# A four-layer graph network with a state-space scan on one core: setup in parts, loops and stage borders re-ordered

## The chip, the core and the metric

The kernel runs on one core of a Trainium2 chip. The time is the device time of one execution in microseconds. TensorE (PE), VectorE (DVE), ScalarE (ACT), GpSimd (POOL) and the DMA queue of SyncE (SP) are programmed separately and meet at semaphores.

## The reference, cut to what is computed

```python
# x (4096, 128), adj (4096, 4096) of zeros and ones with the diagonal set
def L0(x, h0, a, temp, adj):                       # attention
    e = leaky_relu(x @ a[:128] + (x @ a[128:]).T, 0.2)
    U = softmax(where(adj > 0, e, -9e15), axis=1)
    rowsum = sum(U * 0.5 * U, axis=1)
    xi = x * rowsum[:, None]; prop = U @ x; coe = sigmoid(temp)
    feat = coe[2] * (prop - xi) + (1 - coe[2]) * (x + prop - xi)
    feat = sign(feat) * where(abs(feat) > 1e-6, abs(feat) - 1e-6, 0)
    odd = feat - coe[3] * (U @ feat)
    even = (U @ feat) + odd * rowsum[:, None]
    return coe[1] * even + (1 - coe[1]) * (coe[0] * odd + (1 - coe[0]) * h0)
def L1(x): a = adj + I; d = rsqrt(a.sum(1)); return (d * a * d.T) @ (x @ W) + b
def L2(x):
    h = layernorm(relu(adj @ x @ gcn_w + gcn_b)) * ln_g + ln_b
    return mamba(h)       # conv of 4, silu, softplus, scan over 4096 rows,
                          # 256 channels x 16 states, gate, projection
def L3(x): return where(adj < 1, exp(-(1/adj - 1)**2 / 0.5), 0) @ (x @ W + B)
for L in (L0, L1, L2, L3): x = layernorm(x + L(x))
```

For an adjacency of zeros and ones L3 adds nothing. The kernel counts entries that are neither 0 nor 1 and runs a general path only where it finds one.

## The kernel before, in words

A tile is 128 rows of the adjacency: there are NT = 32. Each stage walks over them, and each engine has its own loop, built by `tiles` (two or four steps unrolled in a hardware loop).

**Setup.** One DMA loads x (2 MB), one the attention vector `acol`, sixteen more the weights, and two the first adjacency tiles. PE transposes x (L1039), computes both scores as rows (L1044) and again as columns by 64 products of two columns (L1048). DVE reduces x to its extremes (L1344, L1345), builds the taps of the convolution (L1349), and takes the columns (L1354). A POOL all-reduce gives the maximum over partitions. ACT computes exponentials and one root (L1235 to L1239). DVE then compares scores in groups, `compare` (L1413, four parts of eight), and builds the first value rows (`firstlow`, L1403), of which ACT made the high half (L1248).

**Stage A** (attention). PE transposes a tile (L1069), ACT copies it out as bytes (`mT`, L1267), DVE makes the masks `s1T` (AND with the comparisons, L1438) and `s2T` (XOR, L1447), PE multiplies both with value rows (L1083, L1092) in one group of PSUM. ACT reads half of the result (`ta`, L1259), DVE the rest (`sums`, L1464 to L1471, the last read being L1469, with L1472 signalling the bank free), and after every second tile `pair` (L1481 to L1494) makes `feat`. ACT splits `feat` in high halves (L1272, L1273), DVE makes the low ones (`low`, L1500). A DVE step runs: a part of the next group's compare; the AND; in even steps four lows; sums of the tile two back; the XOR; pair in odd steps. Masks are stored to memory for later stages.

**Stage B** multiplies the stored masks with `y1b` and `y2b` (L1111, L1118), DVE does XOR (L1580), an adjacency check (`check`, L1538), the tail and a normalisation (`norm`: L1542, L1544, root on ACT L1281, L1546, L1547), PE turns and projects (L1136, L1142, bank 5 of PSUM), and ACT and DVE write the halves for stage C (`lowpart`, L1590, L1591). Before B's first product DVE works a chain of small operations (L1514 to L1529) and then masks tile 0.

**Stages C and D** multiply the mask with `y` (L1159) and normalise. Within D, whole blocks of the scan's preparation for chunk 0 (PE L369, ACT, DVE L569 to L580) are placed after given steps by the tables PE_D, ACT_D, DVE_D and SYNC_D.

**The scans.** 4096 rows are 4 chunks of 1024. Each chunk has PER = 32 scan steps (2 halves of channels x 16 states): ACT makes the decay in PSUM (L510), POOL the input `dBu` (L560), DVE scans (L602), copies the last state (L593), reads out against C (`readout`, L596), and PE sums readouts in PSUM (L425). DVE's `readout(i-1)` follows scan i; the readout of the last step of a stretch (steps 0 to 7, then 8 to 31, EARLY = 8) follows at once. Work on the next chunk is placed after given steps (PE_AHEAD, ACT_AHEAD, DVE_AHEAD). At the end of a chunk come the gate (`gated`, L588), the projection (L437), the addition (L618), statistics (L621, L625), the root (L523), `nb` (L630), scaling (L531) and the store (L536); for chunks 0 to 2 these run after steps 1, 5, 6 and 7 of the next.

Between D and the scans a POOL all-reduce (L1214) gathers the count of the check, and DVE writes a flag.

## Time and profile before

| | |
|---|---|
| runs of the kernel before | 1551.47, 1543.91, 1546.07 us, median 1546.07 |
| the profiled execution | 1551.71 us, its span 1549.9 us |
| TensorE busy, VectorE busy | 82%, 79% of the span |
| ScalarE, GpSimd busy | 39%, 31% |
| setup, to the first product of tile 1 | 0 to 90.6 us |
| stage A | 90.6 to 397.0 |
| stage B | to 659 |
| stage C | to 804 |
| stage D | to 986 |
| scans | 996 to 1530, with about 140 us to a chunk |
| the end | to 1549.9 |

A row of a timeline gives the start, the length, the engine and line, the operation with its output and input, how many such instructions it holds, and in brackets the idle time of the engine before it with what ended it. `<-DVEq L1472` names the instruction queue of VectorE at line 1472.

### The profile page before, as it was taken

How to read it: one execution, taken by the hardware profiler on the slowest of the kernel's cores; microseconds unless marked ns; L12 is line 12 of the kernel's file. 1: busy time of each engine (PE TensorE's matmuls, PEld its weight loads, DVE VectorE, ACT ScalarE, POOL GpSimd, SP SyncE). 2: the span in 40 equal slices, each digit the busy share in tenths (PEclk: the TensorE clock that was granted, in tenths of full speed). 3: DMA queues.
4: the chain of work that ended last, by engine and by line, in shares of the span. 5: the costliest groups of instructions: out<-in, count | busy, mean ns of one | idle time of the engine just before them, and what ended most of it. 6: DMA issues, size and time to landing. Idle time of an engine off the chain costs nothing. (4 is left out here: it accounts for less than half of the span.)

```text
span 1549.9 us, 27836 instructions
## 1 busy us (share of the span) xinstructions
PE 1269.7 (82%) x8498; PEld 888.2 (57%) x8498; DVE 1224.4 (79%) x2309; ACT 610.8 (39%) x966; POOL 474.2 (31%) x274
## 2 busy tenths in 40 slices
PE   6289888899799999989989987488768787977663
PEld 4278777788688888868867665233333233323222
DVE  3888888885788888767766456699899899989995
ACT  3734444555111111122222455347536634662432
POOL 0000000000462111110000000377666866676782
PEclk8599999999899999989999999799989988999898
DMA  6279888886578888757767356388666857676791
GB/s 210 91 273 326 316 314 314 315 311 259 211 270 288 286 288 291 252 200 244 247 206 243 141 186 246 116 275 272 237 223 242 302 201 248 245 260 233 269 297 60
DMA packets 97373, 379.99 MB, mean 245 GB/s; under 512 B 12186, under 2 KB 21154, under 8 KB 89122
## 3 DMA queue, kind: packets, MB, share of 16 engines
q1 hardware_dynamic: 93156, 377.24, 70.2%
q10 hardware_dynamic: 4160, 2.10, 0.5%
q8 instruction: 22, 0.36, 0.1%
q14 instruction: 35, 0.29, 0.1%
HBM read 343.09 MB, written 36.21 MB: 245 GB/s over the span
## 5 line engine op out<-in xcount | busy, mean ns | idle before, releaser
L560 POOL TENSOR_TENSOR s2T<-feat,adjt 128x1024 f32<-128x1024 f32 x128 | 381.9, 2986 | 152.9 <-DVE state L593 118.3
L425 PE MATMUL PS<-mT,idf 128*128 128x512 f32 x512 | 265.4, 651 | 109.5 <-DVE mT L596 109.4
L602 DVE TENSOR_TENSOR_SCAN y<-PS,state,s2T 128x1024 f32<-128x1024 f32 x128 | 298.7, 2338 | 31.4 <-ACT PS L510 22.2
L425 PEld LDWEIGHTS PS<-mT,idf 128*128 128x128 f32 x512 | 97.0, 203 | 268.8 <-DVE mT L596 177.1
L510 ACT ACTIVATE PS<-y2b,Aneg 128x1024 f32 (+1 forms) x128 | 142.0, 1116 | 168.9 <-DVE y L602 167.5
L596 DVE TENSOR_TENSOR mT<-y,adjt 128x1024 f32<-128x1024 f32 x128 | 180.6, 1412 | 3.7 <-PE PS L425 3.7
L1083 PE MATMUL PS<-y,s1T 128*128 128x262 f16 x1024 | 133.4, 278 | 52.3 <-DVEq L1472 26.0
L1538 DVE SCALAR_TENSOR_TENSOR adjt<-adjt 128x1024 f32<-128x1024 f32 (+1 forms) x96 | 154.1, 1605 | 11.4 <-DVE xn L1547 6.6
L1281 ACT ACTIVATE rstd<-mv,sc 128x1 f32<-128x1 f32 x96 | 28.3, 295 | 309.6 <-DVE mv L1544 309.6
L1267 ACT ACTIVATE mT<-PS 128x1024 fp8e4<-128x1024 bf16 x128 | 123.8, 1020 | 40.2 <-PE PS L1069 39.9
L1083 PEld LDWEIGHTS PS<-y,s1T 128*128 128x128 fp8e4 x1024 | 96.5, 99 | 68.9 <-issue 54.2
L1159 PE MATMUL PS<-y,s1T 128*128 128x256 f16 x1024 | 127.0, 287 | 0.0
L1092 PE MATMUL PS<-y,s2T 128*128 128x262 f16 x1024 | 122.0, 275 | 4.1 <-DVE y L1403 4.1
L1118 PE MATMUL PS<-y2b,s2T 128*128 128x256 f16 x1024 | 119.8, 276 | 5.9 <-DVE s2T L1580 5.9
L1111 PE MATMUL PS<-y1b,s1T 128*128 128x256 f16 x1024 | 117.6, 273 | 4.1 <-DVE y2b L1500 4.1
L1185 POOL TENSOR_TENSOR feat<-feat,k 128x1024 f32<-128x1024 f32 x4 | 7.7, 1917 | 367.9 <-DVEq L1530 367.9
L1159 PEld LDWEIGHTS PS<-y,s1T 128*128 128x128 fp8e4 x1024 | 105.4, 103 | 16.7 <-issue 0.3
L1118 PEld LDWEIGHTS PS<-y2b,s2T 128*128 128x128 fp8e4 x1024 | 101.6, 99 | 19.0 <-issue 6.4
L1092 PEld LDWEIGHTS PS<-y,s2T 128*128 128x128 fp8e4 x1024 | 99.6, 98 | 21.5 <-DVE y L1403 5.2
L1111 PEld LDWEIGHTS PS<-y1b,s1T 128*128 128x128 fp8e4 x1024 | 99.2, 98 | 16.6 <-DVE y2b L1500 4.4
L1159 PE MATMUL PS<-y,mT 128*128 128x256 f16 x912 | 105.3, 274 | 2.2 <-DVE y L1591 2.2
L1159 PEld LDWEIGHTS PS<-y,mT 128*128 128x128 fp8e4 x912 | 88.7, 98 | 13.6 <-issue 2.9
(213 smaller groups left out, 1668.0 us busy)
## 6 DMA issues: line engine op xcount, KB each, us to landing
adjt<-scratch_bc SPq DMA_DIRECT2D x256, 512.0 KB, 4.6
adjt<-in_adj_dram SPq DMA_DIRECT2D x32, 2048.0 KB, 8.4
adjt<-in_adj_dram SPq DMA_DIRECT2D x32, 1024.0 KB, 5.1
mT<-scratch_mT SPq DMA_DIRECT2D x64, 512.0 KB, 4.8
adjt<-in_adj_dram SPq DMA_DIRECT2D x64, 512.0 KB, 4.9
scratch_mT<-mT SPq DMA_DIRECT2D x32, 512.0 KB, 7.5
scratch_s1T<-s1T SPq DMA_DIRECT2D x32, 512.0 KB, 6.3
s1T<-scratch_s1T SPq DMA_DIRECT2D x32, 512.0 KB, 3.5
```

The costliest lines, as they stand in the source:

```text
L425: ins = p.matmul(PS[:, sums_at(h) + b, :], idf[:], hC[i % NHC][:, b * BANK:(b + 1) * BANK], start=False, stop=(n == DS - 1))
L510: s.activation(decay(i), half(dt4, a, h), ACT.Exp, scale=Aneg[:, h, n:n + 1]).then_inc(S["m_dA"], 1)
L560: g.tensor_tensor(dBu[:, i % 2, :], half(dtu4, a, h), BC[:, i % NB, 0, :], ALU.mult).then_inc(S["m_dBu"], 1)
L596: v.tensor_tensor(hC[i % NHC], hh[:, i % 4, :], BC[:, i % NB, 1, :], ALU.mult).then_inc(S["m_hC"], 1)
L602: v.tensor_tensor_scan(hh[:, i % 4, :], decay(i), dBu[:, i % 2, :], state[:, i:i + 1], ALU.mult, ALU.add).then_inc(S["m_h"], 1)
L1083: p.matmul(PS[:, 2 * op, 0:2 * COLS], s1T[:, op, j * P:(j + 1) * P], y1[:, j, :], start=(j == 0), stop=(j == NT - 1))
L1092: ins = p.matmul(PS[:, 2 * op + 1, 0:2 * COLS], s2T[:, op, j * P:(j + 1) * P], y2[:, j, :], start=(j == 0), stop=(j == NT - 1))
L1111: p.matmul(PS[:, 2 * par, 0:2 * D], s1T[:, par, j * P:(j + 1) * P], y1b[:, j, :], start=(j == 0), stop=(j == NT - 1))
L1118: ins = p.matmul(PS[:, 2 * par + 1, 0:2 * D], s2T[:, par, j * P:(j + 1) * P], y2b[:, j, :], start=(j == 0), stop=(j == NT - 1))
L1159: ins = p.matmul(PS[:, par % 2, 0:2 * D], masks4[par][:, j * P:(j + 1) * P], y[:, j, 0:2 * D], start=(j == 0), stop=(j == NT - 1))
L1267: s.activation(mT[:, par, g * 1024:(g + 1) * 1024], PS[:, 4 + g, :].bitcast(BF16), ACT.Copy, saturate=False).then_inc(S["a_adjE"], 1)
L1538: v.scalar_tensor_tensor(out=a, in0=a, scalar=0.0, in1=a, op0=ALU.is_gt, op1=ALU.not_equal, accum_out=cnt[:, "bcd".index(st), bass.ds(it, ...
```

## The change

**Setup.** `acol` is loaded as two rows and transposed by PE. x comes in four DMAs, each with its semaphore; W1 and Wg come next, then adjacency tile 0, the weights, and tile 1. PE takes transposes and scores in turn (banks g % 3 and 4 + b % 4). The columns come from 32 transposes of the score rows. The first two groups of f1 are broadcast by a product with a replicated vector and copied by ACT, in place of a DMA round trip. DVE reduces x part by part. The taps and the first compare stand behind the exponents' inputs, the other compares ahead of the value columns.

**Stage A.** DVE's step is now: in odd steps four lows; a part of the compare; sums; the AND; the XOR; pair. ACT's high halves of `feat` come in even steps behind the copies, a step later.

**Stage B and its start.** The masks of tile 0 come ahead of the chain of small operations. `norm` takes a function `meanwhile` that runs between the statistics and the wait for the root. In B and C it is the low half of an earlier tile, in D the check of the next. The projections take banks 5 and 6 in turn.

**Stage D.** The tables are timed anew, the last step stands outside the loop, and PE, waiting for DVE's count, gathers it by a product with ones in place of the all-reduce.

**The scans.** Chunk 0 is written out ahead of the loop. The readout of the last step of a stretch follows the next stretch's first scan. The first DVE block for the next chunk follows step 30 in place of 29. Scaling and store of a chunk move from step 7 of the next to steps 8, 9 and 10. `nb` is made by eight tensor_scalars in place of one scalar_tensor_tensor. The last chunk's end runs by halves of 512 rows from the last readout to two output DMAs.

Several semaphores are merged (`z_ta`, `z_var`, `z_std`, `chk_adj`, `cd_ldM`).

```diff
@@ tables
-        DVE_AHEAD = {29: [0]}
+        DVE_AHEAD = {30: [0]}
-        PE_D = {10: range(16), 12: range(16, 20), 14: range(20, 22), 16: range(22, 24)}
-        ACT_D = {10: range(2), 12: range(2, 4), 14: [4], 16: [5, 6], 18: [7, 8], 20: [9, 10], 22: [11, 12]}
-        DVE_D = {24: [0], 26: [1], 28: [2, 3]}
-        SYNC_D = {18: [0], 26: [1]}
+        PE_D = {6: (*range(4), *range(8, 12)), 10: (*range(4, 8), *range(12, 16)), 13: range(16, 20), 16: range(20, 22), 18: range(22, 24)}
+        ACT_D = {11: [0, 1], 14: [2, 3], 17: [4], 19: [5, 6], 20: [7, 8], 21: [9, 10], 22: [11, 12]}
+        DVE_D = {24: [0], 25: [1], 26: [2], 27: [3]}
+        SYNC_D = {21: [0], 28: [1]}
@@ scans, vector
-                    if i > lo:
-                        readout(i - 1)
+                    if i > 0 or not (isinstance(a, int) and a == 0):
+                        readout(c, i - 1)
...
-                readout(hi - 1)
...
-                    v.scalar_tensor_tensor(out=nb8[:], in0=mv8[:, :, 0], scalar=-1.0, in1=rstd8[:], op0=ALU.mult, op1=ALU.mult).then_inc(S["m_r"], 1)
+                    for t in range(TPC):
+                        ins = v.tensor_scalar(nb8[:, t:t + 1], mv8[:, t, 0:1], rstd8[:, t:t + 1], -1.0, ALU.mult, ALU.mult)
+                    ins.then_inc(S["m_r"], 1)
@@ scans, scalar
-                    early({1: lambda: ahead(14, c + 1, a + 1), 7: lambda: (root(), scaled())})
+                    early({1: lambda: ahead(14, c + 1, a + 1), 7: lambda: root(c)})
+            def behind(c, a):
+                return {8: lambda: scaled(c, a, 0, TPC // 2), 9: lambda: scaled(c, a, TPC // 2, TPC), 10: lambda: store(c, a)}
@@ last chunk, vector
+                    for b, got in enumerate((S["e_hC"], S["m_hC"])):
+                        v.tensor_tensor(hC[i % NHC][:, cols[b]], hh[:, i % 4, cols[b]], BC[:, i % NB, 1, cols[b]], ALU.mult).then_inc(got, 1)
...
+                    for b, (due, got) in enumerate((((S["e_yo"], e), S["e_var"]), ((S["m_yo"], c + (CR["m_yo"] + 1)), S["m_var"]))):
@@ setup, sync
-            q.dma_start(xs[:, :, :], A["x"].rearrange("(t p) d -> p t d", p=P)).then_inc(S["s_x"], 16)
-            q.dma_start(acol[:], A["L0_gnn_a"].rearrange("(k d) o -> d (k o)", k=2)).then_inc(S["s_x"], 16)
+            q.dma_start(xTt[0:2, 0, :], A["L0_gnn_a"].rearrange("(k d) o -> k (d o)", k=2)).then_inc(S["s_a"], 16)
+            for k in range(4):
+                q.dma_start(xs[:, 8 * k:8 * k + 8, :], x_rows[:, 8 * k:8 * k + 8, :]).then_inc(S[f"s_x{k}"], 16)
@@ setup, tensor
-            for t in range(NT):
-                ins = p.matmul(PS[:, 0, 2 * t:2 * t + 2], xT[:, t * P:(t + 1) * P], acol[:], start=True, stop=True)
+            for g in range(2):
+                p.matmul(PS[:, 1 + g, :], a2rep[:], xT[:, g * BANK:(g + 1) * BANK], start=True, stop=True).then_inc(S["s_tr0"], 1)
...
+                    ins = p.transpose(PS[:, 0, 2 * t:2 * t + 2], f2row[0:2, t * P:(t + 1) * P], idf[0:2, 0:2])
@@ setup, vector
+            compare(0, 0)
             v.wait_ge(S["s_exd"], 1)
...
+            for part in range(1, 4):
+                compare(0, part)
+            v.wait_ge(S["s_exd"], 2)
@@ stage A, scalar
-                if par == 1 and (static is None or static >= 3):
-                    s.wait_ge(S["a_feat"], it - 1)
-                    for k in (3, 2):
+                if par == 0 and (static is None or static >= 4):
+                    s.wait_ge(S["a_feat"], it - 2)
+                    for k in (4, 3):
@@ stage A, vector
+                if par == 1 and (static is None or static >= 5):
+                    for o in (5, 4):
+                        low(it - o)
...
                     compare(1 - g, q)
+                if static is None or 2 <= static < NT + 2:
+                    sums(it, par, static, it - 2)
                 if static is None or static < NT:
                     v.wait_ge(S["a_adjE"], 4 * (it + 1))
...
                     v.tensor_tensor(blocks(s1w, par), blocks(mw, par), overw[g][:, :, q * 32:(q + 1) * 32], ALU.bitwise_and).then_inc(S["a_s1"], 1)
-                if par == 0 and (static is None or static >= 4):
-                    v.wait_ge(S["a_feat"], it - 2)
-                    for o in (4, 3):
-                        low(it - o)
-                if static is None or 2 <= static < NT + 2:
-                    sums(it, par, static, it - 2)
@@ norm, vector
+                v.bn_aggr(mv[:], bn6[:]).then_inc(S["z_var"], 1)
+                if meanwhile is not None:
+                    meanwhile()
+                v.wait_ge(S["z_std"], inc + before(st))
@@ project, tensor
-                    p.wait_ge(S[st + "_low"], t)
-                    p.matmul(PS[:, 5, 0:D], xTt[:, par, :], W[:], start=True, stop=True).then_inc(S[st + "_y"], 1)
+                    if ringed:
+                        p.wait_ge(S[st + "_low"], t - 1)
+                    p.matmul(PS[:, 5 + par, 0:D], xTt[:, par, :], W[:], start=True, stop=True).then_inc(S[st + "_y"], 1)
@@ end of stage D
-            g.wait_ge(S["s_red"], 3)
-            g.partition_all_reduce(stat[:], red[:], P, RMAX).then_inc(S["s_red"], 1)
+            p.wait_ge(S["s_red"], 3)
+            p.matmul(PS[:, FRONT, 0:4], ones[:], red[:], start=True, stop=True).then_inc(S["s_red"], 1)
...
+            ct(v.tensor_copy(stat[:], PS[:, FRONT, 0:4]))
```

## Rows read from the trace of the kernel before

**Rows 1.** Stages A, D and scans: window, length, busy of PE, PEld, DVE, ACT, POOL, clock, DMA.

```profile
92.00:397.00 305.00, 279.02 (x2916) 245.38 (x2914) 242.13 (x663) 144.21 (x208) 0.00 (x0) 1.00 0.85 308
808.00:986.00 178.00, 146.07 (x1055) 111.14 (x1052) 106.46 (x293) 74.98 (x133) 0.00 (x0) 0.93 0.56 193
996.00:1527.00 531.00, 407.20 (x895) 163.37 (x896) 498.70 (x454) 258.09 (x248) 379.25 (x127) 0.92 0.74 249
```

**Rows 2.** Setup, timeline: start, length, engine, line, operation, idle before.

```profile
10.82 4.42 DVE L1344 TENSOR_REDUCE red<-xs 128x1 f32<-128x4096 f32 x1 [9.82 <-DMA acol<-in_L_gnn_a_dram]
...
51.04 12.76 DVE L1413 TENSOR_SCALAR s1r<-y2b,nf 128x512 fp8e4<-128x512 f32 x32
...
25.58 11.71 PE L1048 MATMUL PS<-acol,feat 128*128 128x2 f32 x64 [0.68 <-ACT f2row L1227]
...
71.60 1.90 PE L1083 MATMUL PS<-y,s1T 128*128 128x262 f16 x8 [23.46 <-DVE y L1403]
```

**Rows 3.** TensorE in stage A, from 207 us.

```profile
208.21 1.05 PE L1069 MATMUL PS<-idb,adjt 128*128 128x128 bf16 x16
...
217.27 1.05 PE L1069 MATMUL PS<-idb,adjt 128*128 128x128 bf16 x16
220.38 1.07 PE L1083 MATMUL PS<-y,s1T 128*128 128x262 f16 x8 [2.05 <-DVEq L1472]
...
228.54 1.05 PE L1069 MATMUL PS<-idb,adjt 128*128 128x128 bf16 x16
```

**Rows 4.** Who waits in stage A, and DMA in its first stretch.

```profile
PE PS L1083 <- DVEq L1472: 26.0, 14, 2.1
...
110.00:130.00 20.00, 18.77 (x201) 16.52 (x199) 17.11 (x48) 9.73 (x14) 0.00 (x0) 1.00 0.94 334
```

**Rows 5.** TensorE from stage A to stage B.

```profile
404.31 1.04 PE L1111 MATMUL PS<-y1b,s1T 128*128 128x256 f16 x4 [4.11 <-DVE y2b L1500]
411.30 1.01 PE L1118 MATMUL PS<-y2b,s2T 128*128 128x256 f16 x4 [5.95 <-DVE s2T L1580]
```

**Rows 6.** VectorE in stage C, two tiles apart.

```profile
741.84 1.23 DVE L1538 SCALAR_TENSOR_TENSOR adjt<-adjt 128x1024 f32<-128x1024 f32 x1 [0.19 <-issue]
...
745.03 0.17 DVE L1546 RECIPROCAL rstd<-rstd 128x1 f32<-128x1 f32 x1 [0.36 <-ACT rstd L1281]
...
750.40 1.23 DVE L1538 SCALAR_TENSOR_TENSOR adjt<-adjt 128x1024 f32<-128x1024 f32 x1 [0.19 <-issue]
```

**Rows 7.** VectorE's longest waits in stage D.

```profile
DVE tails L1622 <- ACT ta L1330: 35.8, 10, 12.2
```

**Rows 8.** From stage D to the scans, GpSimd and VectorE.

```profile
986.13 0.39 POOL L1214 PARTITION_ALL_REDUCE stat<-red  x1 [184.59 <-DVE red L1641]
...
993.38 4.63 POOL L560 TENSOR_TENSOR s2T<-feat,adjt 128x1024 f32<-128x1024 f32 x2 [6.86 <-issue]
995.79 2.35 DVE L602 TENSOR_TENSOR_SCAN y<-PS,state,s2T 128x1024 f32<-128x1024 f32 x1 [8.90 <-POOL s2T L560]
```

**Rows 9.** Seams of the chunk at 1022 to 1162 us, VectorE then others.

```profile
1120.70 1.22 DVE L596 TENSOR_TENSOR mT<-y,adjt 128x1024 f32<-128x1024 f32 x1
...
1121.89 3.31 DVE L596 TENSOR_TENSOR mT<-y,adjt 128x1024 f32<-128x1024 f32 x1
...
1131.13 1.21 DVE L588 TENSOR_TENSOR s1T<-PS,y 128x1024 f32<-128x1024 f32 x1
...
1154.48 2.09 DVE L630 SCALAR_TENSOR_TENSOR nb<-mv,rstd 128x8 f32<-128x8 f32 x1
...
1121.06 3.06 POOL L560 TENSOR_TENSOR s2T<-feat,adjt 128x1024 f32<-128x1024 f32 x1 [0.37 <-DVE state L593]
...
1166.93 7.56 PE L369 MATMUL PS<-f2row,wtap 128*128 x16
```

**Rows 10.** The end.

```profile
1529.82 1.23 DVE L588 TENSOR_TENSOR s1T<-PS,y 128x1024 f32<-128x1024 f32 x1 [2.67 <-PE PS L425]
...
1542.99 0.40 ACTq L536 DMA_DIRECT2D out_dram<-s1r  x1
```

More of the change, by code:

```diff
@@ L279, in half, with chunks @@
             return ap[:, bass.ds((a & 1) * NH + h, 1), :].rearrange("p o t -> p (o t)")
-        def chunks(eng, ahead, parts, steps, tail, c0):
+        def chunks(eng, ahead, parts, steps, tail, c0, behind=None):
             for k in range(parts if c0 else 0):
@@ L422, in steps @@
                             p.matmul(PS[:, sums_at(h) + b, :], skip[:, h, :], half(u4, a, h)[:, b * BANK:(b + 1) * BANK], start=True, stop=False)
+                    last = not more and i == PER - 1
+                    if last:
+                        p.wait_ge(S["e_hC"], 2 if c0 else 1)
+                        p.matmul(PS[:, sums_at(h), :], idf[:], hC[i % NHC][:, cols[0]], start=False, stop=True).then_inc(S["e_y"], 1)
                     p.wait_ge(S["m_hC"], c * PER + (CR["m_hC"] + i + 1))
-                    for b in range(TB):
+                    for b in range(1 if last else 0, TB):
                         ins = p.matmul(PS[:, sums_at(h) + b, :], idf[:], hC[i % NHC][:, b * BANK:(b + 1) * BANK], start=False, stop=(n == DS - 1))
@@ L545, in mamba_scalar @@
                 s.wait_ge(S["d_xTe"], NT)
-            chunks(s, ahead, 15, steps, tail, c0)
+            chunks(s, ahead, 15, steps, tail, c0, behind)
             ch.close(NCH)
@@ L638, in mamba_vector @@
+                    ct.end(2)
             if part is not None:
@@ L906, in tiles @@
             for stop in [*sorted(at), n]:
-                full = start + (stop - start) // per * per if start % per == 0 else start
-                if full > start:
-                    with eng.Fori(0, (full - start) // per) as i:
+                first = min(stop, -(-start // per) * per)
+                full = first + (stop - first) // per * per
+                for it in range(start, first):
+                    step(it, it % per, it)
+                if full > first:
+                    with eng.Fori(0, (full - first) // per) as i:
                         for k in range(per):
-                            step(i * per + (start + k), (start + k) % per, None)
+                            step(i * per + (first + k), k, None)
                 for it in range(full, stop):
@@ L1636, in _ @@
                 v.sem_inc(S[name], credit)
-            tiles(v, stepD, at=between(DVE_D, lambda k: mamba_vector(v, ct, 0, k)))
+            tiles(v, stepD, n=NT - 1, at=between(DVE_D, lambda k: mamba_vector(v, ct, 0, k)))
+            stepD(NT - 1, 1, NT - 1)
             ct.close(NT)
```

356 lines of the change are left out of this document (227 added, 129 removed).

## The prediction

> **What bounds the kernel now.** I read the busy share by stage first, then each stage's timeline, then the waits. No one engine bounds the whole: the span is a chain of stages, each with its own limit.
>
> In stage A TensorE is busy 279.0 of 305 us at the full granted clock [rows 1]. The reader sees two tiles there: the first takes 217.27 − 208.21 = 9.06 us, the second 11.27, with 2.05 of idle that ends with VectorE's last read of a result bank [rows 3]. The waits say that this is the only idle time: 26.0 us in 14 pieces [rows 4]. So A is bound by TensorE, with one wait per pair.
>
> In stage C VectorE's order of work sets the pace: two tiles take 750.40 − 741.84 = 8.56 us, and the root alone leaves 0.36 us empty in each [rows 6]. Stage D has TensorE 82% busy (146 of 178 us) and VectorE 60% [rows 1]; its losses sit where blocks for the scans stand in front of a tile's work: VectorE waited 35.8 us in 10 pieces for ScalarE's half of a product, once 12.2 [rows 7]. In the scans VectorE is busy 498.7 of 531 us [rows 1]: it is the bound, together with waits at the seams. Setup and stage borders are chains of small steps in which no engine is full.
>
> The sum is made against the profiled execution, 1551.7 us; the median is 1546.1, 0.4% less. I take the same saving off both.
>
> **Setup: −11.7, between −7 and −15.** The first product of a value row starts at 71.60 after 23.46 idle; ahead of it stands a chain. Its terms: x and `acol` land at 10.8, and two reductions of 4.42 follow [rows 2]; with x in four parts they run under the transfer, but TensorE's chain, not they, is what comes late. The score columns cost 11.71 us for 64 products at a low clock [rows 2]; 32 transposes of two rows, each ready as its score row is, hang on the row path and end some 1 to 3 us after it. That takes about 9 us off the way to the exponents. The compares, 12.76 us [rows 2], now partly stand where VectorE waited for ScalarE's roots and exponents: some 3 us more. Against it, VectorE's taps (2 us) move behind the exponents' inputs, onto the chain, and ScalarE's 64 high halves start no earlier than the exponents do. 9 + 3 + 2 (the broadcast without a round trip) − 2 = 12; written out step by step it is 11.7. The bounds are the column term alone less the taps (7), and all of the terms (15). All DMAs that move keep one queue; the second adjacency tile goes behind the weights, but tile 1 is first transposed after tile 0's product begins, 40 us later, so I cost that at nothing. If x in parts lands no sooner than in one piece, 1 to 2 us of it are lost.
>
> **Stage A: −25, between −15 and −27.** Sums come ahead of the AND, so the bank is read before VectorE's mask for the next tile but one, not behind it. The 2.05 us of [rows 3] need the last read 2.05 us sooner; the AND (1.2) and, in even steps, four lows (1.1) no longer stand ahead of it, 2.3 in all. Written out step by step with the durations of the trace, TensorE's wait falls to zero. What is late next: TensorE itself, 2 × 9.06 = 18.12 us a pair. VectorE's busy time is 242.1/305 × 20.33 = 16.1 us a pair [rows 1, 3], some 17.9 with its gaps, so it has little room. The waits' total gives 26.0 [rows 4]; I keep 1 back for the two ends. The lower bound is VectorE's gaps growing by 0.7 us a pair, over 15 pairs. The sums now wait for ScalarE's copy ahead of the AND, and behind them on VectorE's queue are both masks, for which TensorE waits; that is the risk priced below. ScalarE's high halves move one step later, behind its copies; nothing needs them before stage B, except the last pair, whose lows come a step later: 1 us at the border.
>
> **A to B: −3, between −1 and −6.** TensorE idles 4.11 for the last low and then 5.95 for masks(0) [rows 5]. The small chain ahead of the mask takes 3.8 us. With the mask first, its wait (5.95) shrinks by about 4 but the chain ends 1.2 later, and the later lows cost 1: 4 − 1 = 3.
>
> **Stages B and C: −14.3, between −8 and −20.** B is TensorE-bound at 7.4 to 7.7 us a tile, so work under the root frees nothing except at waits for xn and the serial projections at its end: −3, and −1.8 at the border to C, since two banks let a projection start ahead of the low half before it. In C the low half (0.35) moves into the root's 0.36 us and takes the gaps around both with it. The new tile is 8.56/2 − 0.30 = 3.98 us. TensorE's tile of 3.8 is under that: 32 × 0.30 = 9.5. The lower end, 6, is the gap alone at half effect; the upper, 12, is TensorE's pace.
>
> **Stage D: −2, between −9 and +5.** The check (1.23) [rows 6] goes into the root's wait of 0.36, so a tile saves at most 0.36 + a gap = 0.4 on VectorE. But the check now lies inside the loop product, copy, tail, statistics, xn, turn, product two tiles on: 3.70 + 0.40 + 2.69 + 0.85 + 0.22 = 7.86 us for two, 3.93 a tile. VectorE's 4.16 falls to that at best. It counts only in the tiles without a block, about 20: −4 with the border. The blocks remain the same work in other places, and the 35.8 us [rows 7] can rise or fall; with less slack I charge 2. No row shows the new places; the bounds are the sizes of one block's wait (half of 12.2) each way.
>
> **D to the scans: −6.8, less 2.** The all-reduce takes 0.39, but the GpSimd then stands 6.86 us before its first `dBu`, and the first scan waits 8.90 for that [rows 8]. A product with ones replaces it and VectorE's copy is 0.2. What is late next is ScalarE's decay at 988.9: scan 0 starts there, 6.8 sooner. `dBu` of steps 0 and 1 then runs inside D, on 2 × 2.3 us of GpSimd, against VectorE: the readout of 1.22 took 3.31 beside a GpSimd product of 3.06 [rows 9]. So up to 2 us for each in D, 2 to 4; I take 2, as one of them falls on gaps.
>
> The Trainium skill speaks of this: "SBUF — State Buffer", section "SBUF: two separate sides", has VectorE and GpSimd share one port pair as an exclusive lock, held for the whole instruction, where VectorE reads two inputs from SBUF. The readouts' pair 1.22 and 3.31 [rows 9] agrees. By that rule alone the two early products would cost D up to 4.6 us, and the sum would be 2.6 less.
>
> **The scans' seams: −10, between −6 and −20.** At the seam after step 31 the last readout ran at once and was blocked (3.31 in place of 1.22), and the gate came at 1131.13 [rows 9]. Behind the next scan it is unblocked: some 2.2 us off, three times, 6.6. At the seam after step 7 the same 2.1 us go, and `nb` of 2.09 [rows 9] becomes eight small steps of 0.16, 1.3. But from step 8 on TensorE is behind: 7.56 us of the next chunk's products [rows 9] stand between sums, so I keep 1.1 of it per seam, 3.4. The scaling (3.2 us on ScalarE) moves past the decays of steps 8 and 9 in halves of 1.6. The lower end is the first seam alone; the upper keeps all on VectorE. Leaving chunk 0 outside the loop costs nothing but code.
>
> **The end: −4.5, between −3 and −6.** From the gate at 1529.82 to the issue at 1542.99 are 13.2 us of steps of 1024 rows one after the other [rows 10]. By halves each engine's second half overlaps the next engine's first: the projection's 3.8, the addition and statistics 3.5 and the scaling 3.2 each hide about half of one: 2.9 to the last issue. The last transfer has 256 KB in place of 512 and lands some 1.6 to 2 us sooner.
>
> **The sum.** 11.7 + 25 + 3 + 14.3 + 2 + 6.8 − 2 + 10 + 4.5 = 75.3, with 0.4 at the border from C to D: 75.7. 1551.7 − 75.7 = 1476.0 for the profiled execution, 1546.1 − 75.7 = 1470.4 for the median.
>
> **Rivals.**
> (1) The transfers bind A. At 0.94 of their time the DMA engines moved 334 GB/s [rows 4], and 0.85 at the average pace of 9.88 us [rows 1] is 8.4 us of transfer a tile, 93% at 9.06. For it: the first stretch is nearly full. Against: TensorE ran two tiles at 9.06 just there. If waits for loads keep the tile at 9.6, A gives 8 and the time is 1487. Chance 0.13.
> By the same page of the Trainium skill, "SBUF — State Buffer", memory gives a core some 358 GB/s; an estimate from it for 3.2 MB a tile is 8.9 us, just under TensorE's 9.06, so it leaves the sum as it is. The 334 at 0.94 agrees.
> (2) Seams and setup give VectorE's full reckoning: 20 and 15, so 13 more: 1457. For it: all blocked readouts are gone. Against: TensorE's 7.56. Chance 0.17.
> (3) D becomes slower by 5 to 12, its blocks hitting a loop with less slack, and `dBu` in it: about 1480. Chance 0.15.
> (4) The other side: in A, sums ahead of the AND tie VectorE to ScalarE's copy of the product just done, so product, copy, sums, AND, product become a ring: the copy, the sums and the AND (0.5 + 1.2 + 1.2 us), exposed in each tile, make a pair 18.1 + 5.9 = 24.0. It decides from 23.0 us a pair (76/15.5 = 4.9 over 18.1), where nothing is left of the whole gain; at 24.0 the time is 1562. Against: TensorE has another tile's product between the two. Chance 0.02, with 0.02 more for about no change.
> (5) GpSimd's 6.86 does not go but moves to wherever its first product is now, or chunk borders and merged semaphores bring waits of their own: 1478. Chance 0.06.
>
> **How the numbers follow.** The forecast, 1462 to 1480, has 0.45. The rivals reach from 1457 to 1487. The terms' bounds together (independent, root of the squares) are ±13, and I widen for what no row shows: 1448 to 1497. A measurement here can tell about 0.5%, 8 us, from no change. Faster by more: 0.96; within: 0.02; slower: 0.02.
>
> **What would show it.** Right: A's tiles at 9.06 without idle, so A in about 281 us; first product near 60; C at 4.0 a tile; scan 0 some 2 us after the last turn, without the 6.86; readouts at seams of 1.2; gates 2.2 us sooner after the seam; last transfer by 1540 in old time. Wrong: idle in A ended by loads or by VectorE's AND; longer waits on ScalarE in D; TensorE or ScalarE ending the waits of steps 8 to 18 in each chunk.

## The result: 45 us faster, where 76 were forecast

The changed kernel takes 1499.6 us (median of 4 runs, 1494.8 to 1506.9) and the kernel before 1545.0 (4 runs, 1543.5 to 1551.5): a ratio of 0.970, with a 95% interval of 0.965 to 0.975. The forecast was 1470.4 with a range to 1497.0, so it was too low by 29 us and the time lies just above the range.

The profiled execution of the changed kernel took 1494.8 us, 18.8 more than the 1476.0 forecast for it. It was the fastest of its four runs, and the profiled one of before was its slowest: the two profiles lie 56.9 us apart, the two medians 45.4. The stages, each from the start of the instruction named to that of the next, as their rows in the timelines give them:

| stage, ends with | before | after | change | forecast |
|---|---|---|---|---|
| setup, first product of A | 71.6 | 56.0 | −15.6 | −11.7 |
| A, first product of B | 325.4 | 305.6 | −19.8 | −25 |
| A to B, first XOR product of B | 14.3 | 8.5 | −5.8 | −3 |
| B, last XOR product | 241.8 | 242.7 | +0.9 | −3 |
| B to C, last products of C's first tiles | 11.8 | 9.8 | −2.0 | −1.8 |
| C, the same of D | 142.7 | 134.6 | −8.1 | −9.9 |
| D, the last reduction | 178.1 | 194.5 | +16.4 | 0 with the 2 for early products |
| D to the scans, first scan | 10.1 | 3.6 | −6.5 | −6.8 |
| scans, last scan | 526.6 | 513.7 | −12.9 | −10 |
| end | 27.5 | 24.0 | −3.5 | −4.5 |

One row decides: stage D. It was forecast at no change and lost 16.4 us; what the other nine rows missed by comes to 2.4 us when it is added up with its signs. The profile after, first by windows (start and end, length, busy time of PE, PE's weight loads, DVE, ACT and POOL, granted clock, DMA share, GB/s):

```profile
75.00:362.00 287.00, 282.02 (x2933) 248.85 (x2934) 245.04 (x664) 146.15 (x209) 0.00 (x0) 0.98 0.93 328
757.00:952.00 195.00, 153.22 (x1056) 115.34 (x1056) 108.85 (x298) 72.66 (x130) 4.69 (x2) 0.89 0.51 179
```

Against [rows 1], TensorE in A is idle 5 of 287 us in place of 26 of 305, and the transfer engines went from 0.85 to 0.93. The clock that TensorE was granted in D fell from 0.93 to 0.89 of full speed.

The setup and the end, timelines of TensorE, VectorE and ScalarE's queue (start, length, engine, line, operation, idle before it):

```profile
5.37 1.97 PE L1139 MATMUL PS<-idf,xs 128*128 128x128 f32 x8 [2.93 <-DMA xs<-in_x_dram]
...
21.34 2.17 PE L1152 MATMUL PS<-idf,f2row 2*128 2x2 f32 x32
...
55.98 1.91 PE L1187 MATMUL PS<-y,s1T 128*128 128x262 f16 x8 [22.98 <-DVE y L1541]
```

```profile
1475.57 1.48 DVE L700 TENSOR_TENSOR s1T<-PS,y 128x512 f32<-128x512 f32 x2 [1.74 <-PE PS L441]
```

```profile
1485.13 0.39 ACTq L587 DMA_DIRECT2D out_dram<-s1r  x1
...
1487.33 0.38 ACTq L592 DMA_DIRECT2D out_dram<-s1r  x1
```

The first transposes of x start at 5.37 and the columns of the scores take 2.17 us; [rows 2] had 11.71. The end issues its last transfer 11.8 us after the gate (1475.57 to 1487.33); [rows 10] had 13.2.

### The profile page after: what moved, and what is told of

Its sections match the earlier page's. It is cut to its first block and busy times, and to the rows that moved or that the text cites. A ratio compares the mean times of both kernels' runs of the same rounds, so it can differ in the third digit from the quotient of the medians.

```text
span 1493.0 us, 27639 instructions
## 1 busy us (share of the span) xinstructions
PE 1249.5 (84%) x8473; PEld 878.1 (59%) x8473; DVE 1217.4 (82%) x2351; ACT 608.2 (41%) x967; POOL 503.1 (34%) x273
## 5 line engine op out<-in xcount | busy, mean ns | idle before, releaser
L444 PE MATMUL PS<-mT,idf 128*128 128x512 f32 x510 | 255.0, 630 | 107.5 <-DVE mT L647 107.5
L444 PEld LDWEIGHTS PS<-mT,idf 128*128 128x128 f32 x510 | 92.8, 195 | 259.7 <-DVE mT L647 173.3
L536 ACT ACTIVATE PS<-y2b,Aneg 128x1024 f32<-128x1024 f32 (+1 forms) x128 | 141.8, 1116 | 155.1 <-DVE y L654 153.7
L647 DVE TENSOR_TENSOR mT<-y,adjt 128x1024 f32<-128x1024 f32 x127 | 166.9, 1314 | 11.7 <-PE PS L444 11.7
L1673 DVE SCALAR_TENSOR_TENSOR adjt<-adjt 128x1024 f32<-128x1024 f32 (+1 forms) x96 | 157.6, 1642 | 16.6 <-DVE xn L1684 7.5
L1384 ACT ACTIVATE mT<-PS 128x1024 fp8e4<-128x1024 bf16 x128 | 124.3, 1024 | 24.5 <-PE PS L1173 24.2
L1264 PE MATMUL PS<-y,mT 128*128 128x256 f16 x912 | 109.6, 281 | 2.2 <-DVE y L1725 2.2
```

The costliest lines, as they stand in the source:

```text
L444: ins = p.matmul(PS[:, sums_at(h) + b, :], idf[:], hC[i % NHC][:, b * BANK:(b + 1) * BANK], start=False, stop=(n == DS - 1))
L536: s.activation(decay(i), half(dt4, a, h), ACT.Exp, scale=Aneg[:, h, n:n + 1]).then_inc(S["m_dA"], 1)
L647: v.tensor_tensor(hC[i % NHC], hh[:, i % 4, :], BC[:, i % NB, 1, :], ALU.mult).then_inc(S["m_hC"], 1)
L1264: ins = p.matmul(PS[:, par % 2, 0:2 * D], masks4[par][:, j * P:(j + 1) * P], y[:, j, 0:2 * D], start=(j == 0), stop=(j == NT - 1))
L1384: s.activation(mT[:, par, g * 1024:(g + 1) * 1024], PS[:, 4 + g, :].bitcast(BF16), ACT.Copy, saturate=False).then_inc(S["a_adjE"], 1)
L1673: v.scalar_tensor_tensor(out=a, in0=a, scalar=0.0, in1=a, op0=ALU.is_gt, op1=ALU.not_equal, accum_out=cnt[:, "bcd".index(st), bass.ds(it, ...
```

## The experiments

Twelve runs were made. Each is of the changed kernel, once as it is and else with an edit; "D" and other stages are lengths as in the table, from the profile. "The tail" of a tile is VectorE's first operation on the tile's product; the distance from one tail to the next is the time of a tile. Five of the runs have the same code for stage D (old tables, products held back) and differ elsewhere; their D is 175.8 to 177.5 us, so differences of under 2 us in D say nothing.

### Stage D: three suspects, one by one

The changed stage's longest waits of VectorE, and its rows around the largest gaps:

```profile
DVE tails L1759 <- ACT ta L1448: 63.9, 22, 7.0
DVE adjt L1673 <- DMA adjt<-in_adj_dram: 5.5, 3, 4.5
```

```profile
916.93 1.23 DVE L1673 SCALAR_TENSOR_TENSOR adjt<-adjt 128x1024 f32<-128x1024 f32 x1 [4.47 <-DMA adjt<-in_adj_dram]
...
927.18 2.29 DVE L1761 TENSOR_TENSOR tails<-tails,bgrow 128x128 f32<-128x128 f32 x1 [0.15 <-DVE tails L1759]
929.51 2.25 DVE L1762 TENSOR_SCALAR tails<-tails 128x128 f32<-128x128 f32 x1
```

```profile
926.98 4.69 POOL L611 TENSOR_TENSOR s2T<-feat,adjt 128x1024 f32<-128x1024 f32 x2 [174.82 <-DVE feat L634]
```

```profile
918.94 6.36 PE L1264 MATMUL PS<-y,s1T 128*128 128x256 f16 x32
```

[Rows 7] had 35.8 us in 10 waits for ScalarE's copy; here are 63.9 in 22. That sum alone is no measure of the loss: a run below has 54.1 us in 17 such waits and a D of 176.5. Three things stand out. The waits themselves, which lie at the blocks; those in tiles without a block are some 0.7 us. A check that waits 4.47 us for its adjacency rows, ahead of the normalisation on VectorE's queue; behind that gap the granted clock is 0.50 (919 to 922 us, the lower of the two levels), and the product takes 6.36 us in place of 3.66. And two small operations, one with two SBUF inputs and one with a single one, that take 0.29 and 0.23 us elsewhere and 2.29 and 2.25 here, beside a GpSimd product.

**Check at the head again.**

```diff
-                if static == 0:
-                    check("d", 0, 0)
+                check("d", it, par)
...
-                norm("d", ..., (lambda: check("d", it + 1, 1 - par)) if static != NT - 1 else None)
+                norm("d", ...)
```

> The changed kernel, with one edit: the adjacency check of stage D stands again at the head of VectorE's step instead of under the root's wait of the tile before. Stage D (first product to the last reduction) took 178.1 us before the change and 194.5 after it. Theory A (the check under the root is the cause: it asks for the adjacency tile one step earlier and no longer covers part of what the blocks for the scans do): D falls to 180 to 184, though tiles without a block go back from 3.66 to about 4.1 us. Theory B (the new places of the blocks are the cause): D stays at 194 or rises by about 4, since plain tiles get slower and nothing else changes. Theory C (the two early input products on GpSimd are the cause): D stays at 194 or above, with the two VectorE operations of 2.3 us at the end still there.

D 191.5, kernel 1496.8. Theory A falls as the main cause: the check explains 3.0 us of 16.4. Where it does so is plain. The rows arrive as late as before, but the check now waits 0.45 us and not 4.47, and TensorE's next product starts 3.0 us sooner (915.98 in place of 918.94).

```profile
917.31 1.23 DVE L1673 SCALAR_TENSOR_TENSOR adjt<-adjt 128x1024 f32<-128x1024 f32 x1 [0.45 <-DMA adjt<-in_adj_dram]
```

**Old tables.**

```diff
-        PE_D = {6: (*range(4), *range(8, 12)), 10: (*range(4, 8), *range(12, 16)), 13: range(16, 20), 16: range(20, 22), 18: range(22, 24)}
-        ACT_D = {11: [0, 1], 14: [2, 3], 17: [4], 19: [5, 6], 20: [7, 8], 21: [9, 10], 22: [11, 12]}
-        DVE_D = {24: [0], 25: [1], 26: [2], 27: [3]}
-        SYNC_D = {21: [0], 28: [1]}
+        PE_D = {10: range(16), 12: range(16, 20), 14: range(20, 22), 16: range(22, 24)}
+        ACT_D = {10: range(2), 12: range(2, 4), 14: [4], 16: [5, 6], 18: [7, 8], 20: [9, 10], 22: [11, 12]}
+        DVE_D = {24: [0], 26: [1], 28: [2, 3]}
+        SYNC_D = {18: [0], 26: [1]}
```

> The changed kernel with the four tables of stage D as before the change (one block of 16 products after step 10, and so on), the check still under the root. Theory A (check under the root): D stays near 192 to 195. Theory B (the new places): D falls to about 174 to 178, under the 178.1 of before, since plain tiles keep their 3.66 us. Theory C: no change in D but for a shift of the last blocks.

D 180.2, kernel 1490.2 (two runs, 1486.4 and 1494.0). Theory B holds for 14.3 of the loss: the four tables, that is the new places of the blocks. Of it 9.2 lie between the tails of tiles 0 and 23 (140.4 to 131.2 us) and 5.1 from there to the tail of tile 31 (49.7 to 44.6). In the second part the distance between the tails of tiles 25 and 26 alone gives 4.4 us (10.34 to 5.95): the wait of 4.47 us for adjacency rows is gone here too, and 0.9 us of such waits are left in all of D. It needs both the check under the root and the new tables, so the first two runs both count it.

**Input products held back.**

```diff
             tiles(g, step)
+            g.wait_ge(S["d_x"], NT)
             mamba_gpsimd(g, 0)
```

> The changed kernel, with GpSimd's first two input products held back until the last tile of stage D is normalised. Theory C (they cost D by the shared port): two VectorE operations of 2.29 and 2.25 us in D go back to 0.29 and 0.23, TensorE's 5.9 us idle after them shrinks by 4, the slow-clock product behind it (5.2 instead of 3.7) is gone, and D falls by 4 to 6 to about 189; the first scan then starts some 2 us later after D. Theories A and B: D falls by 0 to 4 alone. If the 6.9 us of before between the all-reduce and the first input product was due to the all-reduce, it does not come back; if it is due to any first product after a pause, it does.

D 188.9, kernel 1493.7. The early products cost 5.6 with the new tables (3.7 with the old, 180.2 to 176.5 below), and holding them back costs nothing: from D to the first scan are 3.6 us as with them. The two operations are short again:

```profile
926.18 0.29 DVE L1762 TENSOR_TENSOR tails<-tails,bgrow 128x128 f32<-128x128 f32 x1 [0.15 <-DVE tails L1760]
926.51 0.23 DVE L1763 TENSOR_SCALAR tails<-tails 128x128 f32<-128x128 f32 x1
```

**All three.**

> The changed kernel with all three undone in stage D: check at the head of the step, old tables, input products held back. D should be the 178 us of before, within 2. If it is not, something else in the change (the last step outside the loop, merged semaphores, bank of the projections, an earlier start with a slower clock) costs the rest, and I would look at the first tiles of D.

D 179.1, kernel 1481.8: 1.0 from before's 178.1. So the three together are D's loss, within what runs of the same code differ by. They don't add (14.3 + 5.6 + 3.0 = 22.9 against 15.4): the wait for adjacency rows is counted twice, the products cost less beside the old tables, and with these the check is better under the root than at the head, as the next run shows.

**Old tables and products held back, check under the root.**

> The changed kernel with two of its parts of stage D undone: the old tables and GpSimd's first two input products held back to D's end. The check stays under the root. The three single undos gave D 180.2 (old tables), 188.9 (products held back), 191.5 (check at the head) and all three 179.1, from 194.5. If the check under the root is worth what I reckoned (0.3 us in each tile without a block), D is 175 to 176 here and the kernel 1477 to 1479 us. If the check under the root is worth nothing between blocks, as the equal pitch of tiles 11 to 23 with either place suggests, D is 177 to 179. If it costs, D is above 179.1.

D 176.5, kernel 1481.5 (0.958 of before, 0.955 to 0.961). The check under the root is worth 2.6 us of D with the old tables (1.6 to 3.3 by the five runs with this D), and cost 3.0 with the new ones.

### Why the new tables cost

**ScalarE's blocks one step behind TensorE's.** Against the last run:

```diff
-        ACT_D = {10: range(2), 12: range(2, 4), 14: [4], 16: [5, 6], 18: [7, 8], 20: [9, 10], 22: [11, 12]}
+        ACT_D = {11: range(2), 13: range(2, 4), 15: [4], 17: [5, 6], 19: [7, 8], 21: [9, 10], 23: [11, 12]}
```

> As the run with old tables and held-back products, with one edit: each block of ScalarE in stage D stands one step later than TensorE's (after steps 11, 13, 15, 17, 19, 21, 23 instead of 10, 12, 14, 16, 18, 20, 22). The blocks hold the same work. Theory overlap (blocks of two engines after the same step hide each other, and the new tables lost that by giving TensorE's and ScalarE's blocks steps of their own): TensorE's four blocks no longer lie beside ScalarE's and D rises by 6 to 12 us, to 182 to 188. Theory split (the new tables cost by dividing TensorE's first block in two and by two blocks on neighbouring steps at the end): D moves by less than 2.

D 186.3, 9.8 more, at the same work and with TensorE's blocks where they were; the kernel 1489.5 for 1481.5. 7.7 of the 9.8 lie between the tails of tiles 0 and 23. With the shift came two waits for adjacency rows, 3.9 and 2.1 us; what they add to the 9.8 no run separates. The overlap is seen in the kernel before: beside TensorE's block of 13.98 us after step 10 ScalarE waits twice for its results and does its first piece between, the second as the block ends.

```profile
845.95 13.98 PE L369 MATMUL PS<-f2row,wtap 128*128 128x512 f32 x32 [0.31 <-issue]
```

```profile
853.16 1.28 ACT L456 ACT_TABLE_LOAD   x1 [3.73 <-PE PS L369]
...
860.06 1.11 ACT L456 ACTIVATE y1b<-PS,convb 128x1024 f32<-128x1024 f32 x1 [4.49 <-PE PS L369]
```

The same in a run that keeps the old tables (that with stage A written out, below):

```profile
795.67 1.28 ACT L482 ACT_TABLE_LOAD   x1 [4.45 <-PE PS L384]
...
802.57 1.11 ACT L482 ACTIVATE y1b<-PS,convb 128x1024 f32<-128x1024 f32 x1 [4.49 <-PE PS L384]
```

In the shifted run TensorE's own blocks then wait for ScalarE as well:

```profile
820.07 5.25 PE L393 MATMUL PS<-f2row,win 128*128 128x512 f32 x8 [2.45 <-ACT y1b L482]
...
834.80 3.63 PE L400 MATMUL PS<-y1b,wxp 128*40 128x512 f32 x8 [2.27 <-ACT y L488]
```

The changed kernel's tables have TensorE's blocks after steps 6, 10, 13, 16 and 18 and ScalarE's after 11, 14, 17, 19, 20, 21 and 22: not one pair shares a step. That the overlap so lost is what the new tables cost is an inference from this run's 9.8 us; it can stand for the 9.2 us up to tile 23 and not for the 5.1 behind, where only VectorE's and SyncE's blocks were moved. No run moved those two tables alone.

**Two pairs of blocks made one** (on the version with stage A written out; D 177.3 there).

```diff
-        PE_D = {10: range(16), 12: range(16, 20), 14: range(20, 22), 16: range(22, 24)}
-        ACT_D = {10: range(2), 12: range(2, 4), 14: [4], ...}
+        PE_D = {10: range(20), 14: range(20, 22), 16: range(22, 24)}
+        ACT_D = {10: range(4), 14: [4], ...}
```

> The same kernel with one edit to the tables of stage D: TensorE's blocks after steps 10 and 12 become one after step 10 (20 products in place of 16 and 4) and ScalarE's likewise (its first four pieces together). If blocks of two engines hide each other, the separate exposure of the second pair goes: tile 12 takes 3.7 instead of 7.4, tile 10 takes 17.3 plus 3.6 less at most nothing, and one pair of table loads (2 x 1.28 us) goes with it. I expect D at 173 to 176 from 177.3. If TensorE must wait for ScalarE inside the block as long as it would have lost outside, D stays within 1 us.

D 178.0, kernel 1478.5 (1474.4 to 1478.7): no change. From the tail of tile 11 to that of tile 12 are 4.2 us in place of 7.4, but from tile 9 to tile 10 22.3 in place of 17.3: what is saved outside is lost inside the larger block. The forecast of a gain here was wrong.

### Stage A: one stall, at the loop's jump

Behind its first two tiles A takes 9.06 us a tile but for one place, and there VectorE stands with nothing to wait for. TensorE, VectorE and a window of the changed kernel:

```profile
202.33 1.05 PE L1173 MATMUL PS<-idb,adjt 128*128 128x128 bf16 x16
...
211.39 1.05 PE L1173 MATMUL PS<-idb,adjt 128*128 128x128 bf16 x16
217.43 1.91 PE L1187 MATMUL PS<-y,s1T 128*128 128x262 f16 x8 [4.98 <-DVE s1T L1572]
```

```profile
211.43 3.26 DVE L1461 TENSOR_SCALAR f2row<-y2b,nf 128x512 fp8e4<-128x512 f32 x8 [5.67 <-issue]
```

```profile
95.00:115.00 20.00, 20.00 (x216) 17.76 (x214) 18.88 (x51) 11.71 (x17) 0.00 (x0) 1.00 0.97 361
```

**VectorE's loop written out** (on the run with old tables and held-back products).

```diff
-            with v.Fori(1, NT // 8 - 1) as i:
-                for k in range(8):
-                    step(i * 8 + k, k, None)
-            for it in range(NT - 8, NT + 4):
+            for it in range(8, NT + 4):
                 step(it, it % 8, it)
```

> As the run with old tables and held-back products, with one edit in stage A: VectorE's hardware loop over tiles 8 to 23 (two turns of eight tiles) is written out, so that it has no backward jump. In all five profiles of the changed order VectorE stands 4.6 to 5.8 us before tile 16's first compare with nothing to wait for, and TensorE 5.0 us behind it with a slow-clock tile after. Theory fetch (the jump needs instructions that come by a transfer, which is late where the transfer engines are 98% busy, as they now are in A): the idle time goes, A falls from 303 to 305 us to 296 to 299 and the kernel by 5 to 7. Theory load (it is a full transfer queue that holds back the comparison's data, or a random stall): the idle time stays, at the same tile or another.

A 297.2 from 303.9, kernel 1477.4 (1475.7 to 1478.7; 0.955 of before, 0.953 to 0.957): the lowest median of all, from which the 1478.5 with merged blocks can't be told. The idle time is gone, at tile 16 and everywhere, and TensorE works without a gap at the full clock.

```profile
202.12 3.25 DVE L1462 TENSOR_SCALAR f2row<-y2b,nf 128x512 fp8e4<-128x512 f32 x8
```

```profile
75.00:352.00 277.00, 277.00 (x2920) 245.45 (x2918) 244.36 (x664) 145.83 (x208) 0.00 (x0) 1.00 0.96 340
```

That the loop with its jump is the cause is shown. What is late was not tested apart, but the profile's queues say more. The transfers of the stall (205.76 to 211.43 us):

```profile
q1 hardware_dynamic: 310, 2.25, 102.8%
q14 instruction: 2, 0.02, 0.7%
```

Two transfers of an instruction queue lie in it, and in the stall of each of the other eight profiles that kept the loop. In the kernel before, the same loop jumps at 231.97 us, after 0.28 us of idle, and no instruction transfer lies between 225 and 238 us. So the late thing is most likely the loop's instructions. That busier transfer engines are what makes them late does not follow: around the old jump (226 to 232 us) they were 0.96 busy at 358 GB/s, in the new stall 1.03 at 400. Why the old order needed no fetch there, and the new one does, stays open.

### Setup, the hand-over and the ends of chunks

**x in one transfer** (on the run with old tables and held-back products, setup 55.35).

```diff
-            for k in range(4):
-                q.dma_start(xs[:, 8 * k:8 * k + 8, :], x_rows[:, 8 * k:8 * k + 8, :]).then_inc(S[f"s_x{k}"], 16)
+            q.dma_start(xs[:, :, :], x_rows).then_inc(S["s_x0"], 16)
...
```

> As the run with old tables and held-back products, with one edit in setup: x comes by one transfer of 2 MB again, all waits for its parts are for the whole. Setup took 71.6 us to the first product before and 56.0 after, 3.9 more saved than I forecast. Theory parts (x in parts gives the difference, since transposes begin at 5.4 us instead of 10.9): the first product comes 4 to 6 us later, at 60 to 62. Theory vector (the attention vector, loaded before as 4-byte elements, held the start): transposes begin at 8 to 9 and the first product at 57 to 59. Stages behind it unchanged.

Setup 62.0, so 6.7 us come from the parts (runs of the same setup give 55.4 to 56.6). The kernel takes 1487.5 for 1481.5. The first transposes wait for the whole:

```profile
11.21 1.97 PE L1138 MATMUL PS<-idf,xs 128*128 128x128 f32 x8 [8.77 <-DMA xs<-in_x_dram]
```

**The all-reduce back** (on the version with A written out).

```diff
-            p.wait_ge(S["s_red"], 3)
-            p.matmul(PS[:, FRONT, 0:4], ones[:], red[:], start=True, stop=True).then_inc(S["s_red"], 1)
...
-            g.wait_ge(S["d_x"], NT)
+            g.wait_ge(S["s_red"], 3)
+            g.partition_all_reduce(stat[:], red[:], P, RMAX).then_inc(S["s_red"], 1)
...
-            ct(v.tensor_copy(stat[:], PS[:, FRONT, 0:4]))
```

> The kernel of the last study with stage A written out, old tables and held-back products, with one edit: the count is again gathered by GpSimd's all-reduce at the end of stage D, not by TensorE. From D's last reduction to the first scan took 10.1 us before and 3.4 to 3.6 since. Rival (they came with a long pause of GpSimd; without the all-reduce the pause before the first product is as long): the run with held-back products already showed 1.1 us in their place, so this should stay below 4.5.

From D to the first scan 10.0 us in place of 3.4. The kernel takes 1480.7, only 3.3 more than the version without the edit, where 6 to 7 were expected; that one was measured on another chip, and the scans alone differ by more from profile to profile, so the profile is the firmer of the two. GpSimd's rows, as in [rows 8]:

```profile
928.53 0.39 POOL L1320 PARTITION_ALL_REDUCE stat<-red  x1 [182.47 <-DVE red L1776]
935.76 4.63 POOL L611 TENSOR_TENSOR s2T<-feat,adjt 128x1024 f32<-128x1024 f32 x2 [6.84 <-issue]
```

The Trainium skill, "GPSIMD Engine Reference", section "2.1 Instruction dispatch", says that the first call to a newly loaded routine pays about 6 us with no instruction in the profile. The 6.84 and 6.86 after the all-reduce agree in size. Without it, with the products held back, the first product starts 0.2 us after the last normalisation (the 1.1 us named in the expectations lies between the second product and the third). That a routine is loaded in the 6.84 no row shows.

**nb in one instruction** (on the same version).

```diff
-                    for t in range(TPC):
-                        ins = v.tensor_scalar(nb8[:, t:t + 1], mv8[:, t, 0:1], rstd8[:, t:t + 1], -1.0, ALU.mult, ALU.mult)
-                    ins.then_inc(S["m_r"], 1)
+                    v.scalar_tensor_tensor(out=nb8[:], in0=mv8[:, :, 0], scalar=-1.0, in1=rstd8[:], op0=ALU.mult, op1=ALU.mult).then_inc(S["m_r"], 1)
```

> The same kernel with one edit: the eight small tensor_scalars that make nb are again one scalar_tensor_tensor. Measured 1.06 us for the eight against 2.09 for the one beside a GpSimd product and 0.17 without one. Theory VectorE-bound (what I held for half): each of three chunk ends takes 1.0 us more, the scans 3.1 more. Theory TensorE-bound (my reason for keeping only 1.1 us of the seam after step 7): TensorE's products in steps 8 to 18 end the wait whatever VectorE does, and the scans move by less than 1 us.

Each of the three takes 2.09 us again (the line's own rows, ns least, median, greatest):

```profile
L682 DVE SCALAR_TENSOR_TENSOR nb<-mv,rstd x3: 2086/2087/2089, 1092.1 to 1370.9; 128x8 f32<-128x8 f32 x3
```

Against the version without the edit the scan behind it comes 5.65 us after its forerunner in place of 4.62, in all three chunks, and nothing wins that 1.03 back before the next chunk: 3.1 us. The kernel takes 1481.7; on the same chip the one with merged blocks took 1478.5, and the version without any edit 1477.4 on another. The intervals of the ratios overlap, so the rows have to decide: at this seam VectorE is the bound, not TensorE.

**The changed kernel once more.**

> The changed kernel once more, unaltered. Its first profile (1494.8 us) was the fastest of four runs with a median of 1499.6; the profile of the kernel before (1551.5) was its slowest with a median of 1545.0. So the stage table of those two profiles overstates the gain by 11 us. Theory: the stages that carry the spread are A (303 to 306 us in five profiles with VectorE's loop) and the scans (513.7 in that profile, 518 to 521 in four others); here the scans take 517 to 521 us and all other stages are within 1 us of the first profile. Rival: the spread is in stage D or in the setup.

1497.8 us (1494.6 to 1502.4). The profile has D 194.5, A 305.2 and all other stages within 1 us of the first. The scans took 514.5, not 517 to 521: that half of the expectation was wrong. Between profiles the scans lie at 513.7 to 522.8. Between the run on nb (522.8) and its like without the edit (517.8), 3.1 are nb's and 1.7 are longer waits for ScalarE's decay at step 24 (5.77, 6.90 and 6.83 us against 5.57, 6.29 and 5.99). What sets them, and which stage carries the spread of unprofiled runs, stays open.

## Why the prediction was wrong, step by step

**Stage D is the failed step.** I wrote "The blocks remain the same work in other places, and the 35.8 us [rows 7] can rise or fall; with less slack I charge 2", with half of the one wait of 12.2 as the bound. The step left out that in the old tables TensorE's and ScalarE's blocks stand after the same steps and hide one another. Shifting ScalarE alone costs 9.8 us. The tables were in the diff, and the trace of before has TensorE's block of 13.98 us beside one wait of 12.2, so it could have been worked out: the sum of the exposed blocks, not one of them, was the bound. The new tables in all cost 14.3 us, where 2 were charged; 4.4 of these are the wait for adjacency rows, told below.

**The early products.** Contention was forecast at 2, bounds 2 to 4. Measured is 5.6, of which the rows show 4.0 in two blocked operations and 1.5 in the product after the gap (5.18 us in place of 3.66, at a granted clock of 0.69 from 935 to 940 us, a mean of both levels). The term lacked the clock. And the gain of 6.8 never needed them early: held back they start at once. They were priced as a part of the gain.

**The check under the root.** Forecast −4 with 3.93 us a tile. Tiles 3 to 9 take 3.93 in the run with old tables (3.66 and 4.19 in turn), as worked out, and 2.6 us are its worth with old tables. With the new it costs 3.0 by the wait of 4.47 us for adjacency rows, which my list of what is late next did not have: under the root the check stands ahead of the normalisation on VectorE's queue, and asks for its rows a step sooner. Ahead of the load it waits for, SyncE's queue issued the six broadcasts of SYNC_D (900.15 to 904.11 us), and the transfer engines were 1.00 busy from 905 to 911. With the old SYNC_D the wait is gone; that the broadcasts are its cause was not tested apart.

**Stage A.** The order's effect was right: no idle left from the sums, 9.06 us a tile, transfers at 0.93 to 1.0 and not binding (rival 1 falls: TensorE runs at 9.06 beside transfers at 0.97). With the loop written out A gains 28.2, above my bound of 27. Forecast 25, measured 19.8: the stall at the jump costs 6.7 between the two runs that differ by it alone. No row of before showed it.

**Setup.** Forecast 11.7, bound 15, measured 15.6. The mis-sized term is the arrival of x, which I had as a shelter for the reductions only; the parts are worth 6.7.

**A to B and B.** Together −6 forecast, −4.9 measured. The masks came first and the idle before the XOR product went from 5.95 [rows 5] to 0.19. It moved: TensorE idles 4.53 us for the next tiles' normalisation.

```profile
368.86 1.04 PE L1215 MATMUL PS<-y1b,s1T 128*128 128x256 f16 x4 [4.09 <-DVE y2b L1627]
370.08 6.00 PE L1222 MATMUL PS<-y2b,s2T 128*128 128x256 f16 x32 [0.19 <-DVE s2T L1645]
...
387.60 0.47 PE L1240 MATMUL PS<-idf,xn 128*128 128x128 f32 x1 [4.53 <-DVE xn L1684]
```

The tiles after it take 7.3 to 7.4 us as a mean of two, against 7.5 to 7.7 before.

**C.** −8.1 for −9.9. Two tiles take 8.06 us, [rows 6] had 8.56: 4.03 for my 3.98, with the low half (L1725) right ahead of the root's result.

```profile
690.67 0.35 DVE L1725 SCALAR_TENSOR_TENSOR y<-PS,sc,y 128x128 f32 x1
690.96 0.17 DVE L1683 RECIPROCAL rstd<-rstd 128x1 f32<-128x1 f32 x1
...
691.65 1.23 DVE L1673 SCALAR_TENSOR_TENSOR adjt<-adjt 128x1024 f32<-128x1024 f32 x1
...
699.71 1.22 DVE L1673 SCALAR_TENSOR_TENSOR adjt<-adjt 128x1024 f32<-128x1024 f32 x1
```

**D to the scans.** −6.5 for −6.8.

**The scans.** −12.9 for −10, in this profile. The other eleven profiles with the seams as changed give −5.9 to −12.1, so whether the term was too low or too high is not known. The full reckoning for VectorE (rival 2) was put at 20; its own terms, 3 × (2.2 + 2.1 + 0.8), give 15.3. A chunk went from 139.9 to 135.6 (139.2 in the run with old tables and held-back products): the gate comes sooner, but the readout ahead of it now waits 1.41 us for TensorE's sums and is blocked by GpSimd all the same (2.30).

```profile
1087.26 2.30 DVE L647 TENSOR_TENSOR mT<-y,adjt 128x1024 f32<-128x1024 f32 x1 [1.41 <-PE PS L444]
1089.48 1.21 DVE L639 TENSOR_TENSOR s1T<-PS,y 128x1024 f32<-128x1024 f32 x1
```

My reason for keeping 1.1 us of the seam after step 7 (TensorE's 7.56 us [rows 9]) falls with the run on nb: there 1.03 us more on VectorE came out as 1.0 to 1.3 us more from that chunk's gate to the next.

**The end.** −3.5 for −4.5. The last issue comes 11.8 us after the gate, for 13.2 before: 1.4 less, where I had 2.9. The halves of the three steps that I named would give 5.2, and no row bore out the 2.9. From the issue to the end of the span are 5.7 us for 6.9, 1.2 less, where I had 1.6 to 2, which no row gave either.

**The cases.** Rival 3 (D slower by 5 to 12) had the right place and sign at a chance of 0.15 and too small a size. Rivals 4 and 5 fall: no ring in A, and GpSimd's 6.9 us are gone, not moved. Of the 18.8 us by which the profiled run missed, D makes 16.4, A 5.2, B 3.9, C 1.8 and the end 1.0, less 3.9 in setup, 2.8 at A's end and 2.9 in the scans. The other 10 to the medians lie in which runs were profiled. That the misses outside D nearly cancel (+5.2 in A against −3.9 in setup) is luck. My range took the terms' errors as independent; the root of the squares of my own bounds is 14 down and 15 up, not 13, and one term in the sum had no row of its own.

## What to carry to other kernels

Where work of a later stage is laid into a loop, list for each step the blocks of all engines: blocks after the same step can hide one another, here by some 8 to 10 us over seven blocks; blocks on steps of their own are paid one by one. An operation put in front of a result that others wait for brings its own inputs' lateness with it, so look at when its transfer lands. And work that a faster start makes possible earlier need not be done earlier: hold it back if it slows the loop's own operations, as GpSimd's product did here (2.29 us for 0.29).

## What the runs showed of the hardware

The backward jump of VectorE's loop in stage A cost 4.6 to 6.1 us in all nine profiles of the new order that kept it, each time with two transfers of an instruction queue in the idle time and the transfer engines at 1.01 to 1.07. The old order had 0.28 us there, no instruction transfer near it, and the engines at 0.96.

In stage A with the loop written out, in windows of 20 us from 95 to 315 us, the transfer engines were busy 0.97 to 1.02 of the time and moved 343 to 366 GB/s, and TensorE worked without a gap, 9.06 us a tile.

Beside GpSimd's products of 1024 columns (4.69 us for two) VectorE's small operations took 2.0 us longer each, one with a single input from SBUF (L1762, 2.25 us for 0.23) included. On the eight columns of `nb` one operation took 2.09 us (0.17 without a GpSimd product, at the end of the kernel before), and eight of one column in its place 1.06. The Trainium skill, "SBUF — State Buffer", section "SBUF: two separate sides", names as partners in the exclusive lock VectorE's operations with two SBUF inputs or in a two-port mode; that the tensor_scalar here ran in such a mode no row shows.
